# A gated expert stack on Trainium2: two buffers for the copied partial sums, fewer waits, shifted operands

### What is the reference?

```python
x = x + lora_linear(x, cond)          # L0
x = x + masked_weight_linear(x, cond) # L1
x = x + moe(x, cond)                  # L2: shared expert + top 2 of 8, gelu(x Wg) * (x Wu) Wd, weighted
x = x + expert_mlp(x, cond)           # L3: silu(x Wup + bup) * (x Wgate + bgate), then Wdown + bdown
# x: (2, 1024, 256) float32; hidden size 1024 in L2, 512 in L3
```

### What does the change do?

`u_f` gets a buffer for each of the two chains. Waits that other waits imply are left out, on ScalarE above all; TensorE waits once for the low part ahead of the first matmul of a product or down projection, instead of for the high part and later for the low. A tile of 32 bytes ahead of `t_hi` and `t_lo` shifts them. On ScalarE the second chain's seed goes ahead of one weight split. In the step ahead of the last group the splits of its token operands are spread over the step, one of them goes to GpSimd; the loads of the L3 weights are issued in two places, and a few operations of the start and the end change places.

```diff
-        u_f = sb("u_f", [P, 2, MOVE])
+        u_f = sb("u_f", [P, 2, 2, MOVE])
...
+        pad = sb("pad", [P, 8])
         t_hi = [sb("t_hi0", [P, 7, MOVE], F32R), None]
...
-                if q == 2 * QPP - 1:
+                if q in (2 * QPP - 1, 2 * QPP + 1):
                     sp.wait_ge(x2_mm, 4 * B)
-                    for b in range(B):
-                        load_l3(b)
+                    load_l3((q - 2 * QPP + 1) // 2)
...
             def seed(j):
                 act.wait_ge(m1_mm, j + 1)
-                if j >= 2:
-                    act.wait_ge(h_ok if j % 2 else g_ok, 4 * (j // 2 - 1) + 3)
+                if j >= 2 and j % 2 == 0:
+                    act.wait_ge(g_ok, 4 * (j // 2 - 1) + 3)
...
             def copy_u2(j):
                 act.wait_ge(m6_mm, j + 1)
-                if j % 2:
-                    act.wait_ge(c12_ok, j)
-                elif j:
-                    act.wait_ge(h_ok, 4 * (j // 2))
-                nc.scalar.activation(u_f[:, 0, :], b_ps[j % 2][:, :], ACT.Copy).then_inc(u2_cp, 1)
+                nc.scalar.activation(u_f[:, j % 2, 0, :], b_ps[j % 2][:, :], ACT.Copy).then_inc(u2_cp, 1)
 
             def nonlinear(n, i):
                 t = ORDER[i]
-                if n:
+                if n and t in (0, 1):
                     act.wait_ge(hlo_ok, 4 * (n - 1) + i + 1)
...
+                if n == 0:
+                    seed(1)
                 if n + 1 < NSB:
                     high_a1(n + 1, 0)
                     high_a22(n + 1)
+                if n:
+                    seed(2 * n + 1)
+                if n + 1 < NSB:
                     high_s(n + 1, 0)
-                seed(2 * n + 1)
...
             def m1(j):
-                pe.wait_ge(a1_hi, j + 1)
+                pe.wait_ge(a1_lo, j + 1)
...
             def down(n, i):
-                pe.wait_ge(hhi_ok, 4 * n + i + 1)
+                pe.wait_ge(hlo_ok, 4 * n + i + 1)
                 for m in range(KD):
                     for w in (dn_lo, dn_hi):
...
-                pe.wait_ge(hlo_ok, 4 * n + i + 1)
...
             def copy_u3(j):
                 dve.wait_ge(m7_mm, j + 1)
-                if j % 2:
-                    dve.wait_ge(c22_ok, j)
-                elif j:
-                    dve.wait_ge(h_ok, 4 * (j // 2 - 1) + 2)
-                nc.vector.tensor_copy(u_f[:, 1, :], b_ps[j % 2][:, :]).then_inc(u3_cp, 1)
+                nc.vector.tensor_copy(u_f[:, j % 2, 1, :], b_ps[j % 2][:, :]).then_inc(u3_cp, 1)
...
             add_c12(2 * NSB - 1)
+            low_h(NSB - 1, 2)
             gate(NSB - 1, 3)
-            low_h(NSB - 1, 2)
             low_h(NSB - 1, 3)
```

More of the change, by code:

```diff
@@ L427, in _ @@
             for n in range(NSB):
[L428 to L432, removed]
                 if n == FIRST[3]:
@@ L437, in _ @@
                     weights(n + 1)
+                if n == FIRST[3] - 1:
+                    pool.wait_ge(*x_ready(3, 1, 1))
+                    nc.gpsimd.tensor_tensor(t_f(T3 - T1), x_block(1, 1, 1), x_block(1, 0, 1), ALU.subtract
+                                            ).then_inc(t_ok[T3], 1)
                 low_dn(n)
                 if n == FIRST[3] - 1:
+                    low_t(3, B21)
                     low_t(3, T1)
@@ L486, in high_a1 @@
             def high_a1(n, a):
-                act.wait_ge(*gu_loaded(n))
-                if n >= 2:
-                    act.wait_ge(m3_mm, 2 * (n - 2) + a + 1)
+                if a == 0:
+                    act.wait_ge(*gu_loaded(n))
                 j = 2 * (n % 2)
@@ L494, in high_a22 @@
             def high_a22(n):
-                act.wait_ge(*gu_loaded(n))
-                if n >= 2:
-                    act.wait_ge(m3_mm, 2 * (n - 2) + 2)
                 nc.scalar.activation(gu_hi[:, n % 2, :, A22, :], raw_block(n, 1, 1), ACT.Copy).then_inc(a22_hi, 1)
             def high_s(n, a):
-                act.wait_ge(s_ok, 4 * n + 4)
-                if n >= 2:
-                    act.wait_ge(m3_mm, 2 * (n - 2) + a + 1)
+                if a == 0:
+                    act.wait_ge(s_ok, 4 * n + 4)
                 nc.scalar.activation(gu_hi[:, n % 2, a, S1:, :], s_f[:, a, :, :], ACT.Copy).then_inc(sc_hi, 1)
@@ L507, in high_dn @@
                 act.wait_ge(*dn_loaded(n))
-                if n >= 2:
-                    act.wait_ge(down_mm, 4 * (n - 1))
                 nc.scalar.activation(dn_hi[:, n % 2, :, :], raw_down(n), ACT.Copy).then_inc(dn_hi_ok, 1)
@@ L550, in high_h @@
                 act.wait_ge(h_ok, 4 * n + i + 1)
-                if n:
-                    act.wait_ge(down_mm, 4 * (n - 1) + i + 1)
                 nc.scalar.activation(h_hi[:, t, :], g_f[:, t, :], ACT.Copy).then_inc(hhi_ok, 1)
@@ L587, in _ @@
                     high_h(n - 1, 2)
+                    if n == FIRST[3] - 1:
+                        high_t(3, B11)
+                        high_t(3, B21)
                     high_h(n - 1, 3)
+                if n == 0:
+                    seed(1)
                 if n + 1 < NSB:
@@ L600, in _ @@
                 nonlinear(n, 3)
-                if n == FIRST[3] - 1:
-                    high_t(3, B11)
                 high_h(n, 0)
@@ L606, in _ @@
                 high_dn(n)
+                if n == FIRST[3] - 1:
+                    high_t(3, T2)
                 if n + 1 < NSB:
@@ L614, in _ @@
                 if n == FIRST[3] - 1:
-                    for i in (T2, B21, T3, T1, T4, B22):
+                    for i in (T3, T1, T4, B22):
                         high_t(3, i)
@@ L716, in _, with product @@
                 x2(0, c)
-            def product(j, bank, w, t, start, made, w_low=None):
+            def product(j, bank, w, t, start, made):
                 n, a = j // 2, j % 2
@@ L727, in product @@
                                  skip_group_check=True)
-                if w_low is not None:
-                    pe.wait_ge(*w_low)
                 nc.tensor.matmul(bank[:, :], gu_lo[:, n % 2, a, w, :], t_hi[b][:, t, :], start=False, stop=False,
@@ L745, in m1 @@
                 n, a = j // 2, j % 2
-                pe.wait_ge(a1_hi, j + 1)
+                pe.wait_ge(a1_lo, j + 1)
                 if j:
                     pe.wait_ge(h_ok if a == 0 else g_ok, 4 * ((j - 1) // 2) + 1)
-                product(j, a_ps, A11, B11, True, m1_mm, (a1_lo, j + 1))
+                product(j, a_ps, A11, B11, True, m1_mm)
             def m2(j):
-                pe.wait_ge(m1_cp, j + 1)
                 product(j, a_ps, A12, B21, False, m2_mm)
@@ L756, in m6 @@
                 pe.wait_ge(m1_cp, j + 1)
-                pe.wait_ge(sc_hi, j + 1)
-                product(j, b_ps[j % 2], S2, T2, False, m6_mm, (sc_lo, j + 1))
+                pe.wait_ge(sc_lo, j + 1)
+                product(j, b_ps[j % 2], S2, T2, False, m6_mm)
             def m7(j):
@@ L769, in m4 @@
             def m4(j):
+                n, a = j // 2, j % 2
                 pe.wait_ge(u3_cp, j + 1)
-                pe.wait_ge(a22_hi, j // 2 + 1)
-                product(j, b_ps[j % 2], A22, T4, False, m4_mm, (a22_lo, j // 2 + 1))
+                if a == 0:
+                    pe.wait_ge(a22_lo, n + 1)
+                product(j, b_ps[j % 2], A22, T4, False, m4_mm)
             def m3(j):
@@ L788, in down @@
                 if i == 0:
-                    pe.wait_ge(dn_hi_ok, n + 1)
                     pe.wait_ge(dn_lo_ok, n + 1)
-                pe.wait_ge(hhi_ok, 4 * n + i + 1)
+                pe.wait_ge(hlo_ok, 4 * n + i + 1)
                 for m in range(KD):
@@ L816, in _ @@
             m1(0)
-            m2(0)
             pe.wait_ge(w1b_ok, KD)
@@ L820, in _ @@
             m_product(1)
+            pe.wait_ge(m1_cp, 1)
+            m2(0)
             m6(0)
@@ L931, in m_low @@
             def m_low(b):
+                dve.wait_ge(be_mm, b + 1)
+                dve.wait_ge(s_b1, 16)
+                nc.vector.tensor_tensor(b_eff[:, b, :], be_bank(b)[:, 0:KD], b1_col[:, :], ALU.add).then_inc(be_ok, 1)
                 dve.wait_ge(mhi_ok, b + 1)
@@ L935, in m_low @@
                                         ALU.subtract).then_inc(mlo_ok, 1)
-                dve.wait_ge(be_mm, b + 1)
-                dve.wait_ge(s_b1, 16)
-                nc.vector.tensor_tensor(b_eff[:, b, :], be_bank(b)[:, 0:KD], b1_col[:, :], ALU.add).then_inc(be_ok, 1)
             def x2_out(b, c, m):
@@ L981, in add_c22 @@
                     dve.wait_ge(hlo_ok, 4 * (j // 2 - 1) + 2)
-                nc.vector.tensor_tensor(u_f[:, 1, :] if j % 2 else g_f[:, 2, :], e_ps[:, :], u_f[:, 1, :], ALU.add
+                nc.vector.tensor_tensor(u_f[:, 1, 1, :] if j % 2 else g_f[:, 2, :], e_ps[:, :], u_f[:, j % 2, 1, :], ALU.add
                                         ).then_inc(c22_ok, 1)
@@ L986, in add_c12 @@
                 dve.wait_ge(m3_mm, j + 1)
-                dve.wait_ge(u2_cp, j + 1)
                 if j and j % 2 == 0:
                     dve.wait_ge(hlo_ok, 4 * (j // 2 - 1) + 4)
```

(15 more changed lines are left out.)

### Where does the old version spend its time?

How to read it: one execution, slowest core, us unless ns; L and a number is a source line. 1 busy time by engine, 2 the same in 40 slices (tenths; PEclk the granted TensorE clock), 3 DMA queues, 4 the chain that set the end, 5 groups by cost and what they waited for, 6 DMA issues and landing times. The chain is left out here.

```text
span 532.4 us, 6906 instructions
## 1 busy us (share of the span) xinstructions
PE 479.5 (90%) x2056; PEld 376.7 (71%) x2056; DVE 388.1 (73%) x522; ACT 291.2 (55%) x566; POOL 295.9 (56%) x293
## 2 busy tenths in 40 slices
PE   5988999888998999999898889989999998978986
PEld 4866678666777777777677667777777776766764
DVE  2986767787877667566777878776677776877866
ACT  5446455656466554665446564665546645565452
POOL 0338457465755757556575656557575574467500
PEclk9999999999999999999999999999999999988999
DMA  7920030065560301103012030030300000000024
GB/s 168 357 89 2 0 105 15 0 162 78 90 149 0 120 1 60 59 1 119 0 55 65 2 118 0 1 119 2 118 0 2 1 0 1 1 1 1 1 41 119
DMA packets 58645, 29.57 MB, mean 56 GB/s; under 512 B 40560, under 2 KB 52464, under 8 KB 58608
## 3 DMA queue, kind: packets, MB, share of 16 engines
q1 hardware_dynamic: 58608, 29.13, 20.5%
HBM read 27.02 MB, written 2.10 MB: 55 GB/s over the span
## 5 line engine op out<-in xcount | busy, mean ns | idle before, releaser
L726 PE MATMUL bank<-t_hi,gu_hi 128*128 128x512 f32 x392 | 160.5, 409 | 39.6 <-ACT u_f L525 33.9
L1024 DVE TENSOR_TENSOR h_lo<-g_f,h_hi 128x512 fp32r<-128x512 f32 x112 | 93.3, 833 | 88.7 <-ACT h_hi L553 88.6
L734 PE MATMUL bank<-t_lo,gu_hi 128*128 128x512 f32 x392 | 156.0, 398 | 1.6 <-DVE t_lo L966 1.6
L730 PE MATMUL bank<-t_hi,gu_lo 128*128 128x512 f32 x392 | 155.8, 398 | 0.0
L403 POOL TENSOR_TENSOR gu_lo<-s_f,gu_hi 128x512 fp32r<-128x512 f32 x56 | 83.9, 1498 | 84.1 <-ACT gu_hi L504 84.1
L726 PEld LDWEIGHTS bank<-t_hi,gu_hi 128*128 128x128 f32 x392 | 74.0, 189 | 72.6 <-ACT u_f L525 49.4
L525 ACT ACTIVATE u_f<-bank 128x512 f32<-128x512 f32 x56 | 33.4, 597 | 128.0 <-DVE g_f L1012 74.5
L392 POOL TENSOR_TENSOR gu_lo<-raw_gu,gu_hi 128x256 fp32r<-128x256 f32 x56 | 46.7, 835 | 83.8 <-ACT gu_hi L491 83.8
L553 ACT ACTIVATE h_hi<-g_f 128x512 fp32r<-128x512 f32 x112 | 67.7, 631 | 46.7 <-DVE g_f L1012 36.4
L734 PEld LDWEIGHTS bank<-t_lo,gu_hi 128*128 128x128 f32 x392 | 74.1, 189 | 20.4 <-DVE t_lo L966 2.4
L794 PE MATMUL bank<-h_hi,dn_hi 128*128 128x512 f32 x224 | 88.6, 395 | 0.0
(11 more groups left out here) (108 smaller groups left out, 592.3 us busy)
## 6 DMA issues: line engine op xcount, KB each, us to landing
raw_gu<-n_L_cond_skill_gate_dram SPq DMA_DIRECT2D x8, 512.0 KB, 4.1
raw_gu<-in_L_cond_skill_up_dram SPq DMA_DIRECT2D x8, 512.0 KB, 5.5
raw_dn<-n_L_cond_skill_down_dram SPq DMA_DIRECT2D x8, 512.0 KB, 6.3
l_nat<-in_L_cond_weight_dram SPq DMA_DIRECT2D x4, 512.0 KB, 5.9
x_nat<-in_x_dram SPq DMA_DIRECT2D x4, 512.0 KB, 9.8
raw_gu<-_L_cond_shared_gate_dram SPq DMA_DIRECT2D x4, 512.0 KB, 5.7
raw_gu<-in_L_cond_shared_up_dram SPq DMA_DIRECT2D x4, 512.0 KB, 7.4
raw_dn<-_L_cond_shared_down_dram SPq DMA_DIRECT2D x4, 512.0 KB, 7.8
```

What stands on the lines that cost most here:

```text
L726: nc.tensor.matmul(bank[:, :], gu_hi[:, n % 2, a, w, :], t_hi[b][:, t, :], start=start, stop=False, skip_group_check=True)
L730: nc.tensor.matmul(bank[:, :], gu_lo[:, n % 2, a, w, :], t_hi[b][:, t, :], start=False, stop=False, skip_group_check=True)
L734: nc.tensor.matmul(bank[:, :], gu_hi[:, n % 2, a, w, :], t_lo[b][:, t, :], start=False, stop=True, skip_group_check=True).then_inc(made, 1)
L1024: nc.vector.tensor_tensor(h_lo[:, t, :], g_f[:, t, :], h_hi[:, t, :].bitcast(F32), ALU.subtract).then_inc(hlo_ok, 1)
```

### How fast was the old version?

| what | before |
|---|---|
| time, median of 3 (lowest to highest) | 538.12 us (537.77 to 538.73) |
| profiled execution, time and span | 534.21 us, 532.4 us |
| granted TensorE clock, mean | 0.994 of full |
| TensorE busy | 479.5 us, 90% |
| VectorE busy | 388.1 us, 73% |
| ScalarE busy | 291.2 us, 55% |
| GpSimd busy | 295.9 us, 56% |

### What was predicted before the run?

The prediction took the kernel as bound by TensorE, stopping mainly for the copy of the first partial sum. It summed 538.1 - 28 (buffers) - 2 (alignment) - 1 (last group's spread) = 507 us, range 499 to 519.

### Faster or slower?

Faster: a run takes 10.4% less time than it did.

The changed kernel takes 482.57 us (482.32 to 482.75, 4 runs) against 538.42 us (537.77 to 539.02, 4 runs): ratio 0.8963, 95% interval 0.8947 to 0.8978. Its profiled execution spans 480.3 us. The prediction had forecast 507 us with a range of 499 to 519, so the gain of 56 us was nearly twice the forecast one.

What follows compares the result with a forecast made beforehand.

Steps and rivals of the forecast that it cites:

- The main cause: First product matmul after the first sum's copy: 33.9 us of waits from the single buffer, 28 us taken as gained.
- the rest come back as waits for VectorE: What remains of the 33.9 us returns because VectorE has less slack, above all where token operands are combined.
- this queue would come free: ScalarE's queue comes free earlier, so high parts of h and VectorE's low parts move forward; no separate size.
- the product behind the copy's, the fifth of the scheme: Next product needing VectorE's earlier add, three matmuls or about 0.7 us later: it would not wait.
- the spread operands of the last group: Spreading at the last group was counted as a gain of 1 us.
- The tile: Alignment brings products from 398 ns toward the down matmuls' 394 ns: at most 4.7 us, counted as 2.
- The merged waits: Ahead of first matmuls: cost about nothing, because low halves are made most of an iteration ahead.
- The rival: Stall renamed: VectorE equally late for fifth product and third sum's copy, low-half waits add; 540 us; slower given 0.02.

Runs made afterwards that it cites:

- the first four experiments: On the kernel before: two buffers alone 497.51 us, 32-byte tile alone 536.31 us, both 493.9 us; changed kernel with one buffer put back 531.61 us.

### Why was the prediction right in its cause and wrong in its size?

**The main cause was named.** The copy of the first partial sum waited for VectorE to finish with the only buffer, and TensorE waited for the copy. With two buffers alone the kernel took 497.51 us against 538.91 us, 41.4 us of the 56 us; with one buffer put back into the changed kernel it took 531.61 us against 482.57 us.

**The size of that term failed twice.** The prediction took 28 of the 33.9 us that the waits listed for this stall, and let the rest come back as waits for VectorE. Measured, the two buffers alone were worth 41.4 us.

First, 33.9 us was too small. An idle time in the profile begins at the modelled end of the last matmul, about 0.40 us after its start, and in a stream of matmuls the next one starts after 0.23 us. Measured from start to start, 35 gaps between a down matmul and the product behind it were longer than the usual 0.2335 us, by 39.8 us in all; the list has 31. In one of them the second matmul of the last down pair started at about 314.32 us and the product at 316.11 us: 1.79 us, so 1.56 us were lost where 1.40 us was listed.

Second, with two buffers alone almost nothing came back. Two such gaps were left, 0.7 us in all, and a plain step fell from 16.31 to 15.31 us. A step has 66 product and down matmuls, and 15.31/66 = 0.232 us is their spacing: the plain step is TensorE's alone. VectorE did have less idle time, as the prediction said (its busy share rose from 73% to 79%), but its results still came in time. One reason is in the traces: the engine that had waited for the buffer, ScalarE, makes in the same queue the high parts of h that VectorE needs. In a plain step the two behind the copy were done 3.24 and 3.76 us after the step's first down matmul before, and 1.37 and 2.21 us after it with two buffers; VectorE's wait for the high parts fell from 88.6 to 36.9 us. The prediction had seen that this queue would come free and yet counted only a loss.

In the changed kernel, where matmuls follow each other faster, a little did come back, and where the prediction had placed it: the eight steps in which token operands are made take 3.9 us more in all than as many plain steps of 14.96 us. The prediction had said that the product behind the copy's, the fifth of the scheme, would not wait for VectorE's earlier add; in the sixteenth step its weight load does, for 0.39 us.

**A term was missing: the start.** The change moved the second product of the first chain behind a group of small products, the bias sum ahead of a low split, and the second chain's seed ahead of the weight splits. The prediction had no term for this and no row of that stretch. In the trace before, four waits of the first 20 us of products, 0.67, 0.89, 0.88 and 2.37 us, add up to 4.8 us; after, one of 0.37 us is left, and the first down matmul starts at 53.7 instead of 58.8 us. With the start's order added to buffers and tile the time fell from 493.9 to 487.51 us, 6.4 us. That is not the order alone: the two were timed in different sets, and 4.2 us are left by their ratios to the kernel before, 0.9163 and 0.9085; and in the profiled execution without the new order the granted clock was 0.50 from 34.9 to 41.5 us, in the one with it 1.00.

**The other moves were sized at 1 us.** The prediction counted that for the spread operands of the last group. With these, the seed ahead of a weight split, the split L3 loads and the order of the end, the time fell from 487.51 to 482.12 us, 5.4 us. It had no term for the loads: without the split, those of both samples stood in one run ahead of the next expert weights, GpSimd waited 4.95 us for these, and TensorE 2.17 us for the seed, which stood on ScalarE behind the split of GpSimd's sums. How the rest divides was not measured.

**The tile was sized at 2 us and is worth about 3.6 us beside the buffers** (497.51 to 493.9 us; the four runs of each spread by 5.2 and 3.5 us). The estimate used modelled durations, 398 against 394 ns; the spacing of the starts says more: 0.233 to 0.227 us for the products with buffers and tile. Alone the tile gave 2.6 us, and the stall then grew from 33.9 to 40.3 us: while TensorE waits for another engine in each step, a faster matmul mostly waits longer.

**The merged waits were rightly taken as worth nothing:** with all of them put back the changed kernel took 482.12 us, against 482.57 us. The reason given, low halves made most of a step ahead, was too generous: in plain steps of 16.31 us before, those of h were done 5.6 to 6.9 us ahead of their first matmul, which is enough.

**The sum, as measured:** 41.4 (buffers) + 3.6 (tile) + 6.4 (start) + 5.4 (last group, seed, loads, end) - 0.5 (waits) = 56.3 us. These are differences of medians from three sets of runs, in which the kernel before took 538.42, 538.91 and 537.63 us, so the small terms are good to a microsecond or two. The forecast was 28 + 2 + 1 = 31 us. The rival, a stall of the same size under another name, did not come about; what came back is about a tenth of it.

### What carries over to other kernels?

When the bottleneck engine waits in every round for a copy that itself waits for readers of the buffer's old content, a second buffer can be worth more than the listed idle time: count gaps from start to start, and ask which other operations stand in the same queue behind that copy. A faster instruction on the bottleneck engine pays only once that engine no longer waits in every round, so remove the wait first. Cost each part of a change that touches the start and the end from its own stretch of the trace; here those parts were worth some 10 to 12 us, a quarter of the main term.

### What did the runs show of the hardware?

**A buffer's place changes the spacing of matmuls.** With a tile of 32 bytes put ahead of the token operands and nothing else changed, the product matmuls started 0.228 us apart instead of 0.233 us. By the declared sizes of the tiles ahead of them, the operands moved from 32 bytes past a multiple of 64 onto one; that this is what counts is not shown, as no other shift was run. The down matmuls, whose operands were not moved, came closer too, from 0.230 to 0.227 us; no run here tells why.

**A long stall was paid for twice, but not every one.** TensorE's longest stall before, 2.72 us ahead of 468.77 us, was followed by matmuls 0.43 us apart until 471.92 us. This is the window over them (us, matmul busy and count, granted clock, DMA share, GB/s):

```profile
468.80:471.80 3.00, 3.00 (x7) 0.50 0.00 0
```

The granted clock there is 0.50, the lower of its two levels. Each matmul cost 0.2 us more, about 1.4 us for the seven. The Trainium skill, page TensorE: Matmul & The Clock Gate, section HAM oscillation, says that a pause of TensorE can throttle its clock again; the trace agrees in these rows. The length of the pause does not decide it here: in the changed kernel with one buffer put back, TensorE stood still for 2.73 us ahead of 483.83 us, and the granted clock behind it was 1.00; a second stretch at 0.50 in the trace before, from 485.8 to 489.0 us, came behind waits of only 0.93 and 0.67 us. The changed kernel's profile shows no such stretch in the loop, and its four runs spread by 0.4 us, where the 13 runs of the kernel before beside the first four experiments spread by 6 us, with mean granted clocks of 0.979 to 0.992.
